# Experts' head of a five-stage transformer step: batches 0 and 1 normalised, turned and scored in the cross-attention's tail, routing in two halves

### Which function is being tuned?

```python
x = x + _L1_xattn_ref(_layernorm(x), ctx_1024, ctx_1024, ...)
x = x + _L1_ffn_ref(_layernorm(x), gate_weight, e_score_correction_bias, ...)

def _L1_ffn_ref(x, ...):          # H = 128, E = 32, TOP_K = 6, N_GROUP = 8, TOPK_GROUP = 4, SCALE = 2.5
    logits = xf @ gate_weight.T
    scores = jax.nn.sigmoid(logits)
    sfc = scores + e_score_correction_bias[None, :]
    group_scores = sfc.reshape(T, N_GROUP, gs).max(axis=-1)
    _, gidx = jax.lax.top_k(group_scores, TOPK_GROUP)
    masked = jnp.where(smask, sfc, 0.0)                      # smask: the experts of the chosen groups
    _, topk_idx = jax.lax.top_k(masked, TOP_K)
    tw = jnp.take_along_axis(scores, topk_idx, axis=1)
    tw = tw / (tw.sum(-1, keepdims=True) + 1e-20) * SCALE
    combine = zeros.at[arange(T)[:, None], topk_idx].add(tw)
    def expert_step(acc, inp):
        gu, dn, c = inp
        o = jax.nn.silu(xf @ gu[:I].T) * (xf @ gu[I:].T) @ dn.T
        return (acc + c[:, None] * o, None)
    routed, _ = jax.lax.scan(expert_step, zeros_like(xf), (experts_gate_up, experts_down, combine.T))
    shared_out = (jax.nn.silu(xf @ shared_gate_w.T) * (xf @ shared_up_w.T)) @ shared_down_w.T
    return routed + shared_out
```

### What was edited?

The experts' work on batches 0 and 1 up to the logits moves into the cross-attention's tail: VectorE computes their coefficients and normalises two tiles of each, ScalarE the other two, TensorE turns them after the item pv 14 and makes their logits between the items y 3 and w 3, ScalarE keeps the turned rows twice, VectorE makes the low part, and ScalarE takes the sigmoid and then one silu before the block ends. The tiles for it lie in memory that the cross-attention's ring of buffers holds (`dd`, `ge`, `ee`); `staged`, `kT` and `qT` are kept allocated to the end. In the experts' block TensorE starts with the gate and up products of shared units 0 and 1; then come the turns of batches 2 and 3, the down product of unit 0, the logits of batches 2 and 3 and the other shared units. The routing is a generator over a half of the tiles: the first half runs beside the shared units, the second in pieces, two after each of the first eleven routed units, and its weights are turned after the routed units 12 and 14 through bank YB. Three clearings of tiles move from VectorE to GpSimd.

```diff
--- before.py
+++ after.py
@@ -1074,10 +1074,9 @@
         gu_lo = sb(top, "gu_lo", [P, 2, EP + 1, P], F16)
         dn_hi = sb(top, "dn_hi", [P, EP + 1, P], F16)
         dn_lo = sb(top, "dn_lo", [P, EP + 1, P], F16)
-        xctx = ExitStack()
-        staged = sb(xctx, "staged", [P, B * AH * C + B * AH * 32])
-        kT = sb(xctx, "x2_kT", [P, B, C])
-        qT = sb(xctx, "x2_qT", [P, 2, T])
+        staged = sb(top, "staged", [P, B * AH * C + B * AH * 32])
+        kT = sb(top, "x2_kT", [P, B, C])
+        qT = sb(top, "x2_qT", [P, 2, T])
         kb = staged[:, 0:B * AH * C].rearrange("p (b h c) -> p b h c", b=B, c=C)
         va2 = staged[:, B * AH * C:].rearrange("p (b h c) -> p b h c", b=B, c=32)
         a1_ctx = ExitStack()
@@ -1779,6 +1778,16 @@
         x1_sems[0].close()
         a1_ctx.close()
         a1_sems = next_stage()
+        RING, UH = 6, 6
+        dd_hn, ge_hb, ee_x = (sb(top, n, [P, RING * UH * C]) for n in ("dd_hn", "ge_hb", "ee_x"))
+        n_x = B * T
+        hn_m = dd_hn[:, 0:n_x].rearrange("p (t d) -> p t d", d=D)
+        sc = dd_hn[:, n_x:n_x + B * NT * E].rearrange("p (t e) -> p t e", e=E)
+        hb = ge_hb[:, 0:n_x].rearrange("p (b t) -> p b t", b=B)
+        xh = ee_x[:, 0:n_x // 2].bitcast(F16).rearrange("p (b t) -> p b t", b=B)
+        xl = ee_x[:, n_x // 2:n_x].bitcast(F16).rearrange("p (b t) -> p b t", b=B)
...
@@ -1787,14 +1796,10 @@
         with ExitStack() as ctx, nc.Block() as blk:
             TT = B * NT
             UNITS = [range(0, 6), range(6, 12), range(12, 16)]
-            UH = 6
-            RING = 6
             hn = sb(ctx, "x2_hn", [P, 2, NT, D])
             hTb = al[:, 2, :]
             top8 = sb(ctx, "x2_top", [P, 2, AH, 8])
-            dd = sb(ctx, "x2_d", [P, RING, UH, C])
-            ge = sb(ctx, "x2_ge", [P, RING, UH, C])
-            ee = sb(ctx, "x2_e", [P, RING, UH, C])
+            dd, ge, ee = (v[:].rearrange("p (r h c) -> p r h c", r=RING, c=C) for v in (dd_hn, ge_hb, ee_x))
             pT = sb(ctx, "x2_pT", [P, 2, AH, T])
             osb = al[:, 0:2, :]
             rc = sb(ctx, "x2_rc", [P, NT, 4])
@@ -1902,7 +1907,8 @@
                                                 xall[:, n * NT:n * NT + NT, :], ALU.add).then_inc(c_kv, 1)
                         dve.wait_ge(c_kv, kept(x))
                         for t in range(n * NT, n * NT + NT):
-                            nc.vector.bn_stats(stats[:, t, :], xall[:, t, :])
+                            ins = nc.vector.bn_stats(stats[:, t, :], xall[:, t, :])
+                        link(ins)
 
                 def unit(k):
                     n, u = divmod(k, 3)
@@ -1942,6 +1948,25 @@
                 for x in step_items(STEPS - 1) + TAIL:
                     if not kept_by_act(x):
                         keep_side(x)
+                    if x == ("w", 1):
+                        pieces = coefs(link, 0, 2 * NT)
+                        for _ in range(7):
+                            next(pieces)
+                    if x == ("o", last - 1):
+                        for _ in pieces:
+                            pass
+                        nc.vector.memset(rs[:, 1, 0:1], 0.0).then_inc(c_next, 1)
+                    if x == ("o", last):
+                        dve.wait_ge(c_e, 3 * STEPS)
+                        for b in range(2):
+                            for t in (b * NT, b * NT + 1):
+                                ins = nc.vector.tensor_scalar(hn_m[:, t, :], xall[:, t, :], mv[:, t, 0:1],
+                                                              rs[:, 2, t:t + 1], ALU.subtract, ALU.mult)
+                            ins.then_inc(c_next_n, 1)
+                    if x == ("o", last + 3):
+                        for b in range(2):
+                            dve.wait_ge(c_next_xh, b + 1)
+                            nc.vector.tensor_tensor(xl[:, b, :], hb[:, b, :], xh[:, b, :], ALU.subtract)
 
             @blk.scalar
             def _(act):
@@ -2016,6 +2041,23 @@
                 for x in TAIL:
                     if kept_by_act(x):
                         keep_side(x)
+                    if x == ("pv", last + 1):
+                        act.wait_ge(c_next, 1)
+                        for b in range(2):
+                            for t in (b * NT + 2, b * NT + 3):
+                                ins = nc.scalar.activation(hn_m[:, t, :], xall[:, t, :], ACT.Identity,
+                                                           bias=rs2[:, 0, t:t + 1], scale=rs[:, 2, t:t + 1])
+                            ins.then_inc(c_next_na, 1)
+                    if x in (("pv", last + 2), ("pv", last + 3)):
+                        b = x[1] - last - 2
+                        act.wait_ge(c_next_T, b + 1)
+                        act.wait_ge(c_p, 3 * STEPS)
+                        nc.scalar.copy(hb[:, b, :], psum[:, S0 + b, :]).then_inc(c_next_hb, 1)
+                        nc.scalar.copy(xh[:, b, :], psum[:, S0 + b, :]).then_inc(c_next_xh, 1)
+                act.wait_ge(c_next_l, 1)
+                nc.scalar.activation(sc[:, 0:2 * NT, :],
+                                     psum[:, T0 + 1, 0:2 * NT * E].rearrange("p (t e) -> p t e", e=E), ACT.Sigmoid)
+                nc.scalar.activation(rs[:, 3, 0:1], gamma, ACT.Silu)
 
             @blk.tensor
             def _(pe):
@@ -2093,25 +2135,32 @@
                     turn_probs(AG * (STEPS - 1) + g)
                 for x in TAIL:
                     make_side(x)
+                    if x == ("pv", last + 2):
+                        pe.wait_ge(c_sel, 3 * STEPS)
+                        for b in range(2):
+                            pe.wait_ge(c_next_n, b + 1)
+                            pe.wait_ge(c_next_na, b + 1)
+                            turn(S0 + b, lambda t: hn_m[:, b * NT + t, :]).then_inc(c_next_T, 1)
+                    if x == ("y", B - 1):
+                        pe.wait_ge(c_next_hb, 2)
+                        pe.wait_ge(c_pk, AG * STEPS)
+                        for t in range(2 * NT):
+                            ins = mm(psum[:, T0 + 1, t * E:(t + 1) * E], hb[:, t // NT, t % NT * P:(t % NT + 1) * P],
+                                     gateT[:])
+                        ins.then_inc(c_next_l, 1)
 
 
         a1_sems[0].close()
-        xctx.close()
         x2_sems = next_stage()
-        (chain, normed, hT_made1, hT_kept1, f_kept, y_turned1, m_sh, m_xl, m_l, m_sc, m_c, m_cT, m_cs, m_g, m_u, m_b,
+        (chain, scaled, zeroed, normed, normed_a, hT_made1, hT_kept1, f_kept, y_turned1, m_sh, m_xl, m_l, m_sc, m_c, m_cT, m_cs, m_g, m_u, m_b,
          m_sg, m_th, m_h, m_hh, m_hl, m_dn, m_done, m_out) = (sem("s_moe_" + n) for n in (
...
@@ -2145,6 +2194,9 @@
 
             @blk.gpsimd
             def _(pool):
+                nc.gpsimd.memset(gs[:, :, NGRP:], BIG)
+                nc.gpsimd.memset(es[:, :, E:], BIG)
+                nc.gpsimd.memset(cs[:], 0.0).then_inc(zeroed, 1)
                 for k in range(NU):
                     pool.wait_ge(m_hh, k + 1)
                     if k >= 3:
@@ -2155,30 +2207,13 @@
             @blk.vector
             def _(dve):
                 link = Chain(dve, chain)
-                nc.vector.memset(gs[:, :, NGRP:], BIG)
-                nc.vector.memset(es[:, :, E:], BIG)
-                link(nc.vector.memset(cs[:], 0.0))
-                for t in range(TT):
-                    ins = nc.vector.bn_aggr(mv[:, t, :], stats[:, t, :])
-                link(ins)
-                v, y0, y1, t0, t1 = (rs[:, i, :] for i in range(5))
-                link(nc.vector.tensor_scalar(v, mv[:, :, 1], EPS, None, ALU.add))
-                link(nc.vector.tensor_scalar(rsi[:], v.bitcast(I32), 1, None, ALU.logical_shift_right))
-                link(nc.vector.tensor_scalar(y0.bitcast(I32), rsi[:], -1.0, RSQRT_MAGIC, ALU.mult, ALU.add))
-                y, z = y0, y1
-                for _ in range(3):
-                    link(nc.vector.scalar_tensor_tensor(t0, v, -0.5, y, ALU.mult, ALU.mult))
-                    link(nc.vector.tensor_tensor(t1, t0, y, ALU.mult))
-                    link(nc.vector.scalar_tensor_tensor(z, t1, 1.5, y, ALU.add, ALU.mult))
-                    y, z = z, y
-                for t in range(TT):
-                    ins = nc.vector.tensor_scalar(hn[:, t, :], xall[:, t, :], mv[:, t, 0:1], y[:, t:t + 1],
-                                                  ALU.subtract, ALU.mult)
-                    if t % NT == NT - 1:
-                        ins.then_inc(normed, 1)
-                for b in range(B):
-                    dve.wait_ge(hT_kept1, 2 * b + 2)
-                    nc.vector.tensor_tensor(xl[:, b, :], hb[:, b, :], xh[:, b, :], ALU.subtract).then_inc(m_xl, 1)
+                all_coefs(link, 2 * NT, TT)
+                nc.vector.memset(rs[:, 1, 0:1], 0.0).then_inc(scaled, 1)
+                for b in (2, 3):
+                    for t in (b * NT, b * NT + 1):
```

(222 more changed lines are left out.)

### Where does the old version spend its time?

The page is one execution under the profiler, slowest core; times in us unless marked ns, Lnnn a source line. Parts: engine busy times, 40 slices in busy tenths (PEclk is TensorE's granted clock), DMA queues, the critical chain, the costliest instruction groups (busy, mean ns, idle before and its releaser), DMA issues. The chain is left out here.

```text
span 1183.5 us, 17635 instructions
## 1 busy us (share of the span) xinstructions
PE 1042.6 (88%) x6153; PEld 420.1 (36%) x6166; DVE 789.2 (67%) x1637; ACT 624.3 (53%) x1088; POOL 539.6 (46%) x391
## 2 busy tenths in 40 slices
PE   3579999999999999999977888889878886799997
PEld 2223323232233323232333334344334553344443
DVE  6875564656556564767278677777579886766665
ACT  5345654555455545554445656666546663545543
POOL 5415665656565656666330222233235441155554
PEclk9689999999999999999989999999989998899999
DMA  5000000000000000000030000000000000000000
GB/s 160 1 1 1 1 1 1 1 1 1 1 1 2 1 1 1 1 1 1 1 117 10 10 10 9 10 10 10 6 1 1 1 1 2 1 1 10 10 7 12
DMA packets 10850, 12.35 MB, mean 10 GB/s; under 512 B 2005, under 2 KB 9739, under 8 KB 10507
## 3 DMA queue, kind: packets, MB, share of 16 engines
q1 hardware_dynamic: 10763, 11.22, 3.0%
HBM read 8.07 MB, written 1.05 MB: 8 GB/s over the span
## 5 line engine op out<-in xcount | busy, mean ns | idle before, releaser
L613 POOL TENSOR_TENSOR x_acc<-x_acc,x_p 128x1024 f32<-128x1024 f32 (+1 forms) x95 | 224.2, 2360 | 83.7 <-ACT x_p L840 82.3
L690 DVE TENSOR_REDUCE x_pm<-psum 128x2 f32<-128x1024 f32 x128 | 156.6, 1225 | 121.6 <-PE psum L69 121.5
L840 ACT ACTIVATE x_p<-psum 128x512 f32<-128x512 f32 x256 | 138.9, 594 | 154.6 <-PE psum L69 154.6
L69 PE MATMUL psum<-x_p,x_v 128*64 128x512 f32 (+1 forms) x640 | 173.6, 620 | 0.0
L613 POOL TENSOR_TENSOR x_acc<-x_p 128x1024 f32<-128x1024 f32 x32 | 75.2, 2351 | 137.8 <-ACT x_p L840 137.8
L1346 DVE TENSOR_REDUCE a_nm<-psum 128x2 f16<-128x768 f32 (+1 forms) x96 | 100.5, 1052 | 51.2 <-PE psum L69 50.1
L1235 POOL TENSOR_SCALAR_AFFINE_SELECT a_p<-a_p 128x512 f32<-128x512 f32 x64 | 48.4, 757 | 188.6 <-ACT a_p L1544 188.6
L2152 POOL TENSOR_TENSOR moe_hl<-moe_hm,moe_hh 128x512 f16<-128x512 f32 x68 | 79.1, 1164 | 118.5 <-ACT moe_hh L2278 118.5
L1544 ACT ACTIVATE a_p<-psum 128x1024 f32<-128x1024 f32 (+1 forms) x96 | 84.6, 881 | 70.3 <-PE psum L69 69.5
L1875 POOL TENSOR_TENSOR x_e<-x_e,x_ge 128x462 f32<-128x462 f32 (+1 forms) x48 | 50.6, 1057 | 65.5 <-ACT x_e L1983 62.6
L2188 DVE TENSOR_TENSOR moe_th<-psum,moe_sg 128x512 f32<-128x512 f32 x64 | 44.1, 690 | 47.0 <-PE psum L69 33.3
(11 more groups left out here) (381 smaller groups left out, 2210.1 us busy)
## 6 DMA issues: line engine op xcount, KB each, us to landing
staged<-in_gate_up SPq DMA_DIRECT2D x1, 2176.0 KB, 8.5
a_kbd<-a_kg SPq DMA_DIRECT2D x64, 32.0 KB, 1.8
staged<-in_down SPq DMA_DIRECT2D x1, 1088.0 KB, 10.8
xall<-in_x SPq DMA_DIRECT2D x4, 256.0 KB, 3.6
out<-xall SPq DMA_DIRECT2D x4, 256.0 KB, 2.3
wT<-in_square SPq DMA_DIRECT2D x1, 704.0 KB, 6.7
xw<-in_L_xattn_Wq SPq DMA_DIRECT2D x1, 512.0 KB, 6.2
xw<-in_L_xattn_Wk SPq DMA_DIRECT2D x1, 512.0 KB, 7.1
```

The source lines that it names most:

```text
L69: return nc.tensor.matmul(o, lhsT, rhs, start=start, stop=stop, skip_group_check=True)
L613: nc.gpsimd.tensor_tensor(dst, first, pr[0:k, c, :, :], ALU.add).then_inc(sum_done, 1)
L690: ins = nc.vector.tensor_reduce(pm[:, g, c, k::2, 0], psum[:, w:w + 2, :], AX.X, ALU.max)
L840: nc.scalar.activation(pr[0:k, c, e, :], psum[0:k, S0 + e, :], ACT.Exp, bias=mcol[0:C, b:b + 1] if c == NT else 0.0).then_inc(exp_done, 1)
```

### How fast was the old version?

| | |
|---|---|
| device time, median of 3 | 1187.36 us (1185.18 to 1187.42) |
| profiled execution: time / span | 1185.2 us / 1183.5 us |
| busy in the span: PE, DVE, ACT, POOL | 1042.6, 789.2, 624.3, 539.6 us |
| PEld | 420.1 us |
| GpSimd's low part of the hidden values | 68 x 1164 ns |
| VectorE's weighing of the gate half | 64 x 690 ns |
| ScalarE's silu | 68 x 597 ns |
| first pass of a gate or up product | 136 x 385 ns |

### Did it help?

The kernel needs nearly the same time, 0.24% more.

The changed kernel took 1189.35 us (median of 20 runs, 1187.85 to 1191.39), the kernel before 1186.33 us beside it: ratio 1.0024, 95% interval 1.0015 to 1.0033, so 0.24% or 2.8 us slower. The forecast was 1178.0 us. The profiled execution took 1189.76 us, its span is 1188.0 us.

The account below looks back on a forecast made before the run. TensorE was taken as bound by others until the first routed unit, then full, so the end follows that start: -12.8 + 3.5 = -9.3 us gives 1178.0 us, between 1172.5 and 1183.0 us 8 times in 10.

Parts of the forecast that it names:

- 3.5 us lost: Added back among the routed units: 2.5 us for uneven routing pieces, 1 us for the table change and turns between units.
- The end moves with the start of the routed units, plus what they lose afterwards: From the first weighing (1036.32 us before) TensorE is full, 49.41 of 50 us, so an earlier start carries to the end.
- The tail is lengthened by 1.5 us and the shared units start near 998 us: Cross-attention's tail takes over some 3 us each for VectorE and ScalarE, mostly in waits; 1.5 us charged, table loads included.
- The first routed unit is weighed 12.8 us earlier: Half the coefficients, rows, turns, logits and routing leave the path; first weighing near 1023.5 instead of 1036.32 us.
- the forecast's 4.5 us: From the first routing half's end (1019) to the first weighing (near 1023.5): ScalarE's sigmoid and two copies follow.
- The pieces of routing between the units cost 2.5 us: Second half, 9 to 10 us of VectorE in eleven units with 8.5 us idle; uneven pieces lose about 2.5 us.
- The table change and the turns between the units cost 1 us: Among the routed units, ScalarE's function table change and TensorE's turns of weights were charged 1 us together.
- The strongest way to end slower: Tail 4 us longer, down product stall leaves start only 4 us earlier, VectorE bound costs 4 more: 1191 us; slower 0.04.

### Why was the prediction wrong?

The main cause of the outcome: **ScalarE, which works its list in order, reached the two late copies of turned weights (batches 2 and 3, moved between the routed units by the change) 2.86 us before TensorE had made what they copy, and stood there with the next unit's high part behind it.** TensorE idled 2.42 us twice, and seven units took 23.29 us where the kernel before took 16.04. With only these two copies moved one unit later in ScalarE's list, the kernel took 1182.6 us (0.9972 of before, interval 0.996 to 0.9985) instead of being 0.24% slower, and the same seven units took 17.35 us.

The high part's input was ready at 1061.33 us, and it started at 1065.08 us, behind the copy of 1064.60. The Trainium skill, "PSUM — Partial Sum Buffer", section "Engine vs sequencer instructions", says that the queues of ScalarE, VectorE and GpSimd are strictly first in, first out. This trace agrees.

The forecast was 9.3 us faster (1178.0 us, between 1172.5 and 1183.0), from 12.8 us won and 3.5 us lost; 7.58 us were won and 10.11 lost. Point by point:

- *The end moves with the start of the routed units, plus what they lose afterwards.* Right as bookkeeping: 7.58 us won at the start, 2.86 and 7.25 us lost, 2.53 us net in the trace, 2.8 us in the times.
- *The tail is lengthened by 1.5 us and the shared units start near 998 us.* Right: from the statistics of batch 1 to the last statistics it takes 16.52 instead of 15.12 us, and the shared units start at 999.24 us in a trace that was already 0.9 us behind.
- *The first routed unit is weighed 12.8 us earlier.* This step failed: 7.58 us. The wait of TensorE for the first down product was foreseen (until about 1008.5, measured 1009.30), but not what follows from it. After that wait the granted clock was 0.50 until behind 1016 us while TensorE was busy all the time: the logits took 3.46 us (2.05 with the down product moved), unit 2's products began at 1013.83 us, and VectorE stood 2.86 us in the middle of the routing. The first half of the routing was put at 12 us (1007 to 1019) and took 15.79 (1008.14 to 1023.93). From there to the first weighing 4.5 us were forecast and 5.75 measured, as TensorE could turn the weights only behind the last shared unit, 1.72 us later. With the down product moved behind unit 2 the first weighing came 3.8 us earlier. A further 1.4 us of the way are the table load in front of the late sigmoid: without it the stretch from ScalarE's last shared unit to the first weighing took 2.41 instead of 3.83 us. Whether the forecast's 4.5 us had it in isn't said there.
- *The pieces of routing between the units cost 2.5 us.* Right: with the second half left out the first fourteen gaps took 2.60 us less.
- *The table change and the turns between the units cost 1 us.* This step failed by more: 7.25 us. I added up the work (two turns, two copies, a table load) and didn't ask at what point each engine's list would meet it. The table load back for silu costs next to nothing (without it the fourteen gaps took the same 32.40 us); the turns, the copies and the change of batch cost 1.3 us when they meet well. It took both misses to make the kernel slower: with the copies alone moved it is 0.28% faster than before, with the down product alone moved it takes the same time as before (1.000, interval 0.9985 to 1.0015).
- *The strongest way to end slower* named the tail, the down product and VectorE as the bound, with 1191 us. The time was near, 1189.35 us, but partly by luck: the down product was part of it, the tail and VectorE cost 1.4 and 2.6 us instead of the 4 us put on each, and the largest part, the wait for the copies, wasn't named there.

The two misses are separate: with both the copies and the down product moved, the kernel took 1178.96 us, ratio 0.9952 (0.9935 to 0.9969), and stood 7.25 us ahead in the trace, with 11.42 us won and 4.17 lost. That is still short of the 9.3 us of the forecast, by 2 us in the trace and by 3.6 us by the ratio; the nearness of 1178.96 to 1178.0 us is in part the chip, on which the kernel before took 1185.5 us.

### What carries over to other kernels?

When work is put between the units of a full pipeline, its busy time is not its price. For each instruction that waits for another engine, look up where the producer stands in the other engine's list and what stands behind the waiting one; if it waits, everything behind it waits, and a copy that nothing needs soon belongs behind the work that is needed at once. And where TensorE's clock falls in an idle stretch, as it did here from 1.00 to 0.50 in a wait of 3.12 us, price the products behind it at the low clock: this one wait cost the start of the routed units 3.8 us.

### What did the runs show of the hardware?

- TensorE's granted clock was 1.00 from 1004 to 1006 us and 0.50 at the end of a wait of 3.12 us; from 1010 to 1020 us it was 0.63 (0.54 to 0.60 in three other runs of the same order) though TensorE was busy throughout. With that wait gone it was 1.00 in the same stretch, where TensorE was busy only 6.04 us. Waits of 2.42 us between the routed units were followed by 0.50 in some places (from 1076 to 1078 us in the changed kernel) and by 1.00 in others (from 1066 to 1072 us in the same trace).
- The load of a function table took 1.28 us and made the stretch in which it stood 1.42 us longer. The Trainium skill, "ScalarE: Activation LUTs", section "What ACT_TABLE_LOAD costs", states the same 1283 ns for the load and adds about 1380 ns of draining for each switch; here nothing of the size of that second part is seen, as sigmoid starts at 1027.76 us, 1.29 us after the load began.
- A sum on VectorE took over three times its usual time while GpSimd was at work. In VectorE's and GpSimd's timeline of the changed kernel:

```profile
1008.09 1.15 POOL L2204 TENSOR_TENSOR moe_hl<-moe_hm,moe_hh 128x512 f16<-128x512 f32 x1 [6.94 <-ACT moe_hh L2346]
1008.14 1.38 DVE L2239 TENSOR_TENSOR moe_sfc<-dd_hn,ebias 128x256 f32<-128x256 f32 x1
...
1031.02 0.41 DVE L2239 TENSOR_TENSOR moe_sfc<-dd_hn,ebias 128x256 f32<-128x256 f32 x1
```

The same sum of the same shape took 1.38 us beside GpSimd, ending 0.28 us after GpSimd's instruction, and 0.41 us alone. The Trainium skill, "Advanced Engine Details and Errata", section "GPSIMD Details", says that GpSimd shares an interface for reading and one for writing with VectorE, and that it conflicts with VectorE's instructions of two SBUF inputs; these lines agree. That this overlap was the cause was not tested in a run of its own.
